# Second layer of a graph network: the harmonics product of the second quad moves from VectorE to ScalarE

**Profile.** One profiled execution on the slowest core, in us unless ns is written; L12 is line 12 of the kernel. 1 busy time (PEld: TensorE's weight loads), 2 busy tenths in 40 slices (PEclk: granted clock), 3 DMA queues, 4 the chain that ended last, 5 costly groups with the idle time before them and its releaser, 6 DMA issues. The chain is left out here.

```text
span 4846.9 us, 109396 instructions
## 1 busy us (share of the span) xinstructions
PE 3738.5 (77%) x31805; PEld 2947.9 (61%) x31805; DVE 3705.8 (76%) x7179; ACT 1406.0 (29%) x3804; POOL 3129.1 (65%) x3202
## 2 busy tenths in 40 slices
PE   3888888888888888877999956666677777776676
PEld 2566666665666666667999845555555555555554
DVE  8988888888888887665888557777777777777775
ACT  3544444444444443330000412221111122221121
POOL 1677777777777777772000267777777777777775
PEclk9988888888888888888999978888888888888887
DMA  6555555555555555547999323333333333333332
GB/s 179 124 131 131 129 126 131 130 129 125 132 132 126 127 133 131 131 110 230 303 303 303 119 72 77 76 76 76 77 76 77 76 76 76 76 76 76 76 76 54
DMA packets 607374, 591.91 MB, mean 122 GB/s; under 512 B 183845, under 2 KB 489734, under 8 KB 606966
## 3 DMA queue, kind: packets, MB, share of 16 engines
q1 hardware_dynamic: 418438, 254.18, 22.3%
q0 software_dynamic: 150528, 258.71, 19.3%
q10 hardware_dynamic: 38320, 78.01, 5.0%
HBM read 431.87 MB, written 158.72 MB: 122 GB/s over the span
## 5 line engine op out<-in xcount | busy, mean ns | idle before, releaser
L1046 POOL DMA_INDIRECT messages<-stage,place x1568 | 1550.6, 989 | 538.3 <-issue 419.8
L2944 POOL DMA_INDIRECT q_fg<-f,q_index x1568 | 1525.6, 973 | 491.7 <-issue 451.2
L1387 PEld LDWEIGHTS ps_m<-by_attr,turned 128*128 128x128 f32 x6272 | 1047.7, 217 | 168.7 <-issue 152.3
L1387 PE MATMUL ps_m<-by_attr,turned 128*128 128x160 f32 x6272 | 1110.3, 338 | 15.9 <-ACT stage L1288 15.9
L3198 PE MATMUL q_ps_m<-q_prod,q_onehot_sh 128*32 128x160 f32 x12544 | 643.5, 358 | 362.8 <-DVE q_sums L3006 362.3
L1127 DVE SCALAR_TENSOR_TENSOR turned<-rel_row,quarter,flipped 128x512 f32<-128x512 uint8 x784 | 528.6, 746 | 344.1 <-PE ps_m L1387 341.1
L1355 PE MATMUL ps_y<-w_xy,xt 32*128 32x256 f32 (+3 forms) x1176 | 489.1, 726 | 323.4 <-ACT xz L1245 323.4
L3198 PEld LDWEIGHTS q_ps_m<-q_prod,q_onehot_sh 128*32 128x32 f32 x12544 | 427.5, 128 | 487.6 <-DVE q_sums L3006 353.3
L3006 DVE SCALAR_TENSOR_TENSOR q_sums<-q_ps_m,split_q,q_sums 128x161 f32 x784 | 301.4, 384 | 331.5 <-issue 242.6
L1135 DVE STREAM_TRANSPOSE by_attr<-by_node 128x2048 f32<-128x2048 f32 (+1 forms) x294 | 551.1, 1925 | 4.7 <-ACT by_node L1248 4.7
L1984 PE MATMUL ps_g<-rows_in,local 128*128 128x161 f32 x3328 | 459.0, 300 | 34.4 <-DVE local L1940 34.4
(11 more groups left out here) (265 smaller groups left out, 4112.5 us busy)
## 6 DMA issues: line engine op xcount, KB each, us to landing
nat<-in_edge_attr SPq DMA_DIRECT2D x392, 256.0 KB
rows_in<-messages ACTq DMA_DIRECT2D x208, 324.0 KB, 3.4
rows_in<-messages SPq DMA_DIRECT2D x208, 324.0 KB, 3.4
rel_row<-rel_rows SPq DMA_DIRECT2D x98, 256.0 KB, 3.6
messages<-stage,place POOLq DMA_INDIRECT x1568
q_fg<-f,q_index POOLq DMA_INDIRECT x1568
q_a<-in_edge_attr SPq DMA_DIRECT2D x196, 64.0 KB
messages<-zeros SPq DMA_DIRECT2D x25, 324.0 KB, 3.1
```

The lines of the kernel that those rows point to most:

```text
L1046: nc.gpsimd.indirect_dma_start(out=msgs, out_offset=bass.IndirectOffsetOnAxis(ap=place[:, r, k:k + 1], axis=0), in_=stage[:, r, k, :], in_ ...
L1387: last = nc.tensor.matmul(ps_m[g % BANKS][:, k % 2 * D0:k % 2 * D0 + D0], turned[:, r, half, k * P:(k + 1) * P], by_attr[:, r, k, :, half] ...
L2944: nc.gpsimd.indirect_dma_start(out=fg[:, i, place_of(v), :], out_offset=None, in_=f_tab, in_offset=bass.IndirectOffsetOnAxis(ap=index[:, i ...
```

**Timings so far.**

| | before |
|---|---|
| median time | 4840.04 us |
| profiled execution, its time | 4849.01 us |
| its span | 4846.9 us |
| busy over the span: TensorE matmul, VectorE, ScalarE, GpSimd | 77%, 76%, 29%, 65% |
| 3000 to 4700 us (second layer): matmul / weight load / VectorE / ScalarE / GpSimd busy | 1194.63 / 918.49 / 1285.63 / 339.73 / 1294.26 us |
| product with the harmonics in 3000 to 4800 us | 214.0 us, 176 instructions of 1216 ns |
| granted TensorE clock in 3000 to 4700 us | 0.83 of full speed |

**Task.**

```python
h = silu(edge_scalars @ (Wfc1 / 4)); w = h @ (Wfc2 / 8)      # [E,16] -> [E,64] -> [E,192]
w0, w1, w2, w3 = w[:, :64], w[:, 64:128], w[:, 128:160], w[:, 160:192]
e0, e1 = f0[edge_src], f1[edge_src]                          # [E,64], [E,32,3]: one gathered row of 160
sh0, sh1 = edge_attr_sh[:, :1], edge_attr_sh[:, 1:4]         # the four harmonics of an edge
mid0 = w0 * e0 * sh0
mid1 = w3 * einsum('eum,em->eu', e1, sh1) / sqrt(3)
mid2 = w1[:, :, None] * e0[:, :, None] * sh1[:, None, :]
mid3 = w2[:, :, None] * e1 * sh0[:, :, None]
# means of mid0..mid3 over the edges of each destination node, then linear maps, gate, residual, layer norm
```

**Change tried.** VectorE's product covers the first quad of a batch only. The second quad's 16 blocks (4 tiles by 4 harmonics, 128x32 each) are made by ScalarE, each by one Copy with the harmonic as scale per partition, behind the index cast of the same batch. A new semaphore orders them against the loads of the harmonics, the next one-hots in the same buffer, and the node sums of the second quad.

```diff
--- before.py
+++ after.py
@@ -2841,6 +2841,7 @@
                 s_a4 = [sem(f"a4_{h}") for h in range(AHEAD)]
                 s_fg = [sem(f"fg{i}") for i in range(RING)]
                 s_index, s_hot, s_hsum, s_oh = sem("index"), sem("hot"), sem("hsum"), sem("oh")
+                s_oh_act = sem("oh_act")
                 s_scal_t, s_hid, s_step = (sem(n) for n in ("scal_t", "hid", "step"))
                 s_msg, s_add = sem("msg"), sem("add")
                 s_full, s_clear, s_fc, s_fr = (sem(n) for n in ("full", "clear", "fc", "fr"))
@@ -2873,6 +2874,7 @@
                     def load_harmonics(t, h):
                         k = t * AHEAD + h
                         reached(sp, s_oh, k - AHEAD + 1)
+                        reached(sp, s_oh_act, k - AHEAD + 1)
                         sp.dma_start(a4[:, h, :, :], of4[:, bass.ds(k * 2, 2), :]).then_inc(s_a4[h], 16)
 
                     def load_base(i):
@@ -2962,6 +2964,7 @@
 
                     def onehots(t, h):
                         k = t * AHEAD + h
+                        reached(dve, s_oh_act, k - AHEAD + 1)
                         dve.sem_inc(s_begun, 1)
                         oh = onehot[:, h, :, :]
                         nc.vector.tensor_tensor(oh, numbers.unsqueeze(1).broadcast_to([P, BATCH, 32]),
@@ -2971,8 +2974,8 @@
                         with nc.allow_low_precision("sums of four zeros and ones are exact"):
                             nc.vector.tensor_reduce(hot_sum[:, h, :, :], oh.rearrange("p (g v) m -> p g m v", v=QUAD), AX.X, ALU.add).then_inc(s_hsum, 1)
                         dve.wait_ge(s_a4[h], (t + 1) * 16)
-                        nc.vector.tensor_tensor(onehot_sh[:, h, :, :, :], oh.unsqueeze(2).broadcast_to([P, BATCH, 4, 32]),
-                                                a4[:, h, :, :].rearrange("p g (v c) -> p (g v) c", c=4).unsqueeze(3).broadcast_to([P, BATCH, 4, 32]),
+                        nc.vector.tensor_tensor(onehot_sh[:, h, 0:QUAD, :, :], oh[:, 0:QUAD, :].unsqueeze(2).broadcast_to([P, QUAD, 4, 32]),
+                                                a4[:, h, 0, :].rearrange("p (v c) -> p v c", c=4).unsqueeze(3).broadcast_to([P, QUAD, 4, 32]),
                                                 ALU.mult).then_inc(s_oh, 1)
 
                     def scalars(t, h):
@@ -3099,6 +3102,16 @@
                         act.sem_inc(s_begun, 1)
                         nc.scalar.copy(index[:, h, :], src_q[:, bass.ds(k * 2, 2), :].rearrange("p j v -> p (j v)")).then_inc(s_index, 1)
 
+                    def second_quad(t, h):
+                        k = t * AHEAD + h
+                        act.wait_ge(s_hot, k + 1)
+                        act.wait_ge(s_a4[h], (t + 1) * 16)
+                        for v in range(QUAD):
+                            for c in range(4):
+                                last = nc.scalar.activation(onehot_sh[:, h, QUAD + v, c, :], onehot[:, h, QUAD + v, :], ACT.Copy,
+                                                            scale=a4[:, h, 1, 4 * v + c:4 * v + c + 1])
+                        last.then_inc(s_oh_act, 1)
+
                     def take(i, added, full=full):
                         slot = act.value_load(tile_slot[0:1, bass.ds(i, 1)], min_val=0, max_val=SLOTS_E - 4)
                         act.wait_ge(s_add, added)
@@ -3128,6 +3141,7 @@
                                 take(tile, t * (4 * AHEAD) - 4)
                             if not last:
                                 indices(t + 1, h)
+                            second_quad(t, h)
                             if tile is not None and h > 0:
                                 stepped(act, k * 2 + 1)
                                 if h < 3:
@@ -3189,6 +3203,8 @@
                     def node_sums(k, h, g, ones):
                         j = k * 2 + g
                         pe.wait_ge(s_oh, k + 1)
+                        if g:
+                            pe.wait_ge(s_oh_act, k + 1)
                         pe.wait_ge(s_msg, j + 1)
                         reached(pe, s_add, (j - 1) * 2)
                         for v in range(QUAD):
```

**After the run.** The edit hardly moved the run time (-0.34%).

The changed kernel took 4826.44 us (median of 9 runs, 4820.16 to 4834.69) against 4841.77 us before (9 runs, 4835.47 to 4848.92): a ratio of 0.9966, 95% interval 0.9956 to 0.9976, so 15.3 us faster. Its profiled execution took 4838.36 us, more than any of its nine timed runs, with a span of 4836.6 us, 10.3 us under the span of before.

A forecast was written before the change was run, and what follows sets the result against it. The prediction took GpSimd's gathers, 1.277 us each, to bound the second layer. It summed 4840 - 4 (work shed by VectorE) + 2 (delay from ScalarE's instructions) = 4838 us, no measurable change, range 4815 to 4862 us.

The forecast's parts named there:

- GpSimd sets the pace: Second layer: 1410 gathers at 0.972 + 0.305 = 1.277 us each fill the 1800 us stretch, about 10 us at most waiting.
- What VectorE sheds is off the path: Second layer: about half the harmonics product, 106 us in the stretch, leaves VectorE and becomes waiting; worth 0 to 10 us.
- VectorE will wait more for gathered rows: Second layer: VectorE already waits 77.7 us for gathered rows, and the work it sheds turns into more of that wait.
- ScalarE's 16 instructions take 2 to 3.5 us a batch: ScalarE, each batch: 16 added small instructions cost 2 to 3.5 us; it is busy 2.0 of 10.2 us, so has room.
- Their delay costs 0 to 5 us: Next batch's first step ends 2 to 3.5 us later on most batches; VectorE recovers, GpSimd isn't held; cost 0 to 5 us.
- The sum, 4838 us, and no measurable change: Whole kernel: 4840 - 4 + 2 = 4838 us; chance 0.66 of within 0.3%, 0.18 faster, 0.16 slower.
- The strongest way to a slower time: Small ScalarE instructions cost 0.3 us or more each, 5 us a batch; VectorE's steps, then gathers, wait: 4918 us.

**Why the prediction was right and wrong.**

The main cause of the 15.3 us: VectorE's shorter product stretches fewer of GpSimd's gathers, which set the pace, and stretches them less: in the two profiled executions their busy time fell from 1525.6 to 1517.5 us while their idle time stayed at 492. With the product halved and nothing given to ScalarE the kernel took 4804.7 us against 4845.5, that is 41 us less, and the excess of its gathers over 0.949 us each fell from 37.6 us to none. ScalarE's copies, where the change puts them, gave 22 to 25 us of it back (22 between the medians, 25 when each kernel is set against the one before in its own job); moved ahead of the index cast, with the same work, they left the kernel at 4808.7 us.

- *GpSimd sets the pace, 1.277 us a gather with no waiting to speak of.* Right: in the traces of before, of after and of five of the six experiments the gathers' idle time is 491.6 to 492.4 us, of which 478 are 1566 gaps of 0.305 us, 11 to 12 one longer wait near the stage's start and 3 the gap ahead of the first gather.
- *What VectorE sheds is off the path, worth 0 to 10 us.* This step failed. It took the gathers' mean of 0.972 us as GpSimd's own speed. The median is 0.949, and the difference was VectorE's doing: a gather that started while one of certain VectorE instructions ran ended 0.82 us after that instruction's end, however early it had started. The product with the harmonics, with both inputs in SBUF, made 28.3 of the 37.6 us. That it takes both was shown with the harmonics read from PSUM: 166 gathers then started with over 0.2 us of a 1221 ns product to go, and none was stretched to its end. The term was worth 41 us, not 4, though the product got shorter by 0.53 us and not by 0.6.
- *VectorE will wait more for gathered rows.* Hardly, even with the product halved alone: 84 us against 78, for 94 us of work shed; the idle time ahead of its additions of node sums grew more, from 229 to 305 us. In the changed kernel the wait for rows fell to 1.2 us instead, and the idle time ahead of the additions rose to 408 us. ScalarE's late copies make TensorE's steps, and with them VectorE, come behind the landings: with the same copies moved ahead of the index cast, VectorE waited 89 us for rows.
- *ScalarE's 16 instructions take 2 to 3.5 us a batch.* Right, at the upper end: 3.49 us.
- *Their delay costs 0 to 5 us, since VectorE makes it good within the batch and GpSimd isn't held.* Half of it held: GpSimd waited for no step. But the delay cost 22 to 25 us in another way. While VectorE starts each message when its rows land, its product falls within 0.5 us behind a gather's start nearly every time (190 of 196 with no copies on ScalarE), and 0.68 us fit ahead of the next start. Once late, it drifts over the gathers (62 of 196 in the changed kernel). Beside the whole product, which never fits, the same copies cost 54 us.
- *The sum, 4838 us, and no measurable change.* The time of 4826.4 us lies inside the range of 4815 to 4862, but the forecast of no change was wrong by a little more than the 0.3% it was drawn at: 0.34% faster, interval 0.24 to 0.44. The sum came near because two terms that were both too small, -4 for -41 and +2 for some +25, partly cancel; that is luck.
- *The strongest way to a slower time, steps and then gathers waiting for ScalarE.* It didn't happen. The cost of ScalarE's part came by stretched gathers, not by waits.

What stays open: the two profiled executions show 8 of the 15.3 us in the gathers; that the rest of the medians' difference lies there too is likely, as timed runs of the changed kernel scatter by 14.5 us and its profiled execution was slower than all of them, but no trace of a timed run shows it. Why exactly the rhythm of the landings puts the product behind a gather's start was read from the timelines and not tested beyond moving the copies. What makes the clearing of sums, a copy with one input in SBUF, stretch gathers too (3.8 us before) was not tested. And a whole product with one PSUM input, without the extra wait of TensorE, was not tried.

**What to carry to other kernels.**

When an engine paces a stage with instructions of one kind, compare their mean with their median before taking the mean as the engine's speed: 24 ns of difference here hid 37 us. For GpSimd, look at what VectorE runs when a long gather starts; here a product with two SBUF inputs cost the pacing engine all of its remaining length but some 0.13 us, though neither engine shows a wait. And work given to an idle engine goes where that engine waits anyway: ahead of ScalarE's wait for the rows 3.5 us a batch cost 4 to 5 us in all, behind it 22 to 25 us.

**What the hardware showed that was not expected.**

- A gather that starts while VectorE's product with the harmonics runs ends 0.82 us after the product. This hold, which reads like a lock, shows up as busy time of the gather (up to 1.88 us for 0.95 before the change), not as idle time, so no list of waits names it.
- But for near ties, the order of the two starts decides: a gather that began 0.15 us ahead of a product ran its 0.95 us undisturbed, and so did the product its 0.68 us; one that began 0.04 us behind a product's start took 1.47 us. "SBUF — State Buffer" of the Trainium skill, section SBUF: two separate sides, has it that whichever starts first gets the ports for its whole instruction and the other fully blocks. Toward the gather that agrees.
- The gather holds the product up too, but briefly. Over the eight traces 47 products of half size started within 0.02 us behind a gather's start; they took 0.70 to 0.72 us instead of 0.68, and all ended 0.72 us behind that start. Those that started over 0.04 us behind it kept their length. So the gather's hold was over some 0.04 us behind its start (0.72 - 0.68) and didn't last its 0.95 us, and the measurement decides.
- Adding 0.57 us a batch of VectorE work under which no gather was stretched (93 started with over 0.17 us of it to go) made the changed kernel 17 to 20 us slower (4826.4 to 4846.8 us), by when the product ran.
- 16 copies of 128x32 on ScalarE with a scale per partition, 306 ns each by their records, overlap and take 3.49 us in a row. "ScalarE: Activation LUTs" of the Trainium skill, section What ACT_TABLE_LOAD costs, gives 186 ns, 93 ns for a pointer operand and 0.833 ns a column, by which 32 columns are estimated at 306 ns, and an overlap of 93 ns back to back, so an estimated 213 ns apart; the trace agrees ((3.49 - 0.31) us / 15 = 212 ns).
